# A weight load split around the first gather, and half a filling product more, in a routed feed-forward kernel

**Profile.** The page is one execution under the profiler, slowest core; times in us unless marked ns, Lnnn a source line. Parts: engine busy times, 40 slices in busy tenths (PEclk is TensorE's granted clock), DMA queues, the critical chain, the costliest instruction groups (busy, mean ns, idle before and its releaser), DMA issues.

```text
span 293.0 us, 6122 instructions
## 1 busy us (share of the span) xinstructions
PE 277.0 (95%) x1422; PEld 223.6 (76%) x1423; DVE 162.5 (55%) x360; ACT 145.1 (50%) x297; POOL 111.9 (38%) x90
## 2 busy tenths in 40 slices
PE   6999999999998999999999999989999999999960
PEld 3987888777776887886888888868888888788830
DVE  0893653988986977634534733873656533333410
ACT  3716524323575877546536544864666534343420
POOL 0000000002217157076683854374564565553430
PEclk9999999999999999999999999999999999999995
DMA  7995211104898999898597597597484765756252
GB/s 234 407 371 207 79 38 68 42 2 69 251 360 278 278 342 382 275 297 160 142 325 152 88 312 142 103 274 174 74 138 84 133 107 102 139 111 110 38 74 39
DMA packets 17587, 51.26 MB, mean 175 GB/s; under 512 B 3552, under 2 KB 3552, under 8 KB 17504
## 3 DMA queue, kind: packets, MB, share of 16 engines
q0 software_dynamic: 9824, 22.88, 40.3%
q1 hardware_dynamic: 7136, 25.81, 24.0%
q10 hardware_dynamic: 576, 2.10, 1.8%
HBM read 36.02 MB, written 16.85 MB: 180 GB/s over the span
## 4 chain that ended last, share of the span: by engine, by line
PE 54%; DMA 18%; DVE 9%; issue 8%; ACT 4%; POOL 3%; POOLq 1%; ACTq 0%; DVEq 0%
PE bank L955 15%; PE bank L957 14%; PE bank L956 14%; DMA out_rows<-o_sb,row_i 11%; DMA xg<-y_rows,row_i 5%; PE bank L1043 4%; PE bank L948 3%; ACT w_hi L436 2%; POOL out_rows L1228 2%; DMA xT<-x_t 2%; PE bank L1020 2%; DVE lane_hot L788 2%; PE bank L981 1%; DVE w_lo L654 1%; DVE z_lo L805 1%
## 5 line engine op out<-in xcount | busy, mean ns | idle before, releaser
L1228 POOL DMA_INDIRECT out_rows<-o_sb,row_i x38 | 63.1, 1661 | 69.1 <-ACT o_sb L473 37.6
L955 PE MATMUL bank<-w_hi,x_hi 128*128 (+1 forms) x152 | 63.1, 415 | 0.3 <-issue 0.3
L957 PE MATMUL bank<-w_hi,x_lo 128*128 (+1 forms) x152 | 59.5, 391 | 0.0
L956 PE MATMUL bank<-w_lo,x_hi 128*128 (+1 forms) x152 | 59.4, 390 | 0.0
L654 DVE TENSOR_TENSOR w_lo<-raw,w_hi (+1 forms) x72 | 45.4, 686 | 7.6 <-ACT w_hi L436 6.6
L1211 POOL DMA_INDIRECT xg<-y_rows,row_i x40 | 41.2, 1029 | 22.0 <-DVE row_w L819 7.9
L459 ACT ACTIVATE bcond<-bank 128x256 f32<-128x256 f32 x46 | 17.7, 386 | 54.8 <-PE bank L957 54.7
L473 ACT COPY o_sb<-bank 128x512 f32<-128x512 f32 x46 | 26.9, 584 | 32.8 <-PE bank L957 32.8
L436 ACT CAST w_hi<-raw (+1 forms) x72 | 39.6, 618 | 2.6 <-issue 2.6
L825 DVE SCALAR_TENSOR_TENSOR acond<-bank,row_w,bcond 128x256 f32<-128x256 f32 x38 | 18.4, 484 | 39.8 <-ACT bcond L459 38.8
L805 DVE TENSOR_TENSOR z_lo<-bank,z_hi 128x256 fp32r<-128x256 f32 x46 | 19.4, 421 | 36.7 <-ACT z_hi L463 35.0
(11 more groups left out here) (154 smaller groups left out, 382.0 us busy)
## 6 DMA issues: line engine op xcount, KB each, us to landing
raw<-weights SPq DMA_DIRECT2D x24, 768.0 KB, 7.6
y_rows<-y_sb SPq DMA_DIRECT2D x8, 256.0 KB, 2.0
out_rows<-o_sb POOLq DMA_DIRECT2D x8, 256.0 KB, 7.7
xT<-x_t ACTq DMA_DIRECT2D x3, 512.0 KB, 7.7
xg<-y_rows,row_i POOLq DMA_INDIRECT x40, 4.5
out_rows<-o_sb,row_i POOLq DMA_INDIRECT x38, 5.0
xT<-x_t SPq DMA_DIRECT2D x1, 512.0 KB, 7.3
wcond<-cond_w SPq DMA_DIRECT2D x1, 512.0 KB, 9.4
```

The source lines that it names most:

```text
L955: mm(acc, hi(c), wh(c), start=(c == 0), stop=False)
L956: mm(acc, hi(c), wl(c), start=False, stop=False)
L957: last = mm(acc, lo(c), wh(c), start=False, stop=(c == of - 1))
L1228: pool.indirect_dma_start(out=out, out_offset=bass.IndirectOffsetOnAxis(ap=row_i[:, b:b + 1], axis=0), in_=o_sb[:, b % OUTS], in_offset=No ...
```

**Old kernel.**

- time, median of 3: 294.13 us (292.78 to 294.87)
- profiled execution, its span: 294.81 us, 293.0 us
- TensorE / VectorE / ScalarE busy: 277.0 (95%) / 162.5 / 145.1 us
- filling products: from 1.47 us, 3.78 us for two products (four matmuls of 512 columns)
- fourth entry's load: issued from 79.53 us, 10.8 us to landing
- ScalarE's first piece of the fourth entry: 99.01 us
- DMA, 87 to 91 us; 93 to 97 us; 99 to 101 us: 435 and 356; 184 and 187; 320 GB/s

**Computes.**

```
y = x @ W.T + 2 * sum_e gates[e] * ((x @ A[e].T) @ B[e].T)      # gates: top 2 of 8, softmax
scores = sigmoid(y @ gate_w.T) + bias                           # top 4 of 16, normalised: cw
out = sum_e (silu(y @ Wg[e].T) * (y @ Wu[e].T) * cw[:, e]) @ Wd[e].T
out += silu(y @ Sg.T) * (y @ Su.T) @ Sd.T
return x + out
```

**Modification.** The load of the fourth entry is issued in two parts: its first half where the whole load was, its second half after the first gather has landed, ahead of the wait for the split of entry 1 and the fifth entry's load. TensorE multiplies 256 more columns of zeros ahead of the h stage.

```diff
-            def load(n, place):
+            def load(n, place, halves=(0, 1)):
                 row = sp.value_load(table[0:1, ROW, bass.ds(n, 1)], min_val=1, max_val=E)
-                for a in range(0, WROW, HALF * PIECE):
+                for half in halves:
+                    a = half * HALF * PIECE
                     sp.dma_start(raw[:, place * WROW + a:place * WROW + a + HALF * PIECE],
...
             sp.wait_ge(w_split, 1)
-            load(RAWS, 0)
+            load(RAWS, 0, halves=(0,))
             entries = sp.value_load(entry_count[0:1, 0:1], min_val=TOPK + 1, max_val=ENTRIES)
             for n in range(1, RAWS):
                 announce(n, 0)
 
             sp.wait_ge(gathered[0], 16)
+            load(RAWS, 0, halves=(1,))
             sp.wait_ge(w_split, 2)
             load(RAWS + 1, 1)
             announce(0, 1)
...
-            def keep_busy(products):
+            def keep_busy(products, columns=512):
                 for _ in range(products):
-                    mm(psR[:], zero[:, 0:P], zero[:, 0:512], start=True, stop=True)
+                    mm(psR[:, 0:columns], zero[:, 0:P], zero[:, 0:columns], start=True, stop=True)
 
             pe.wait_ge(zero_ready, 1)
             keep_busy(2)
+            keep_busy(1, 256)
```

**Predicted.** The prediction took TensorE to bound the kernel, busy 277.0 us of a 293.0 us span. Its terms, 0.7 + 1.2 - 0.6 = 1.3 us of gain, gave 292.8 us, range 291.3 to 294.5 us.

**After the run.** New time over old: 1.0189, so slower.

The changed kernel takes 299.99 us (median of six, 299.85 to 300.21), the kernel before, measured beside it, 294.5 us (292.78 to 295.82): a ratio of 1.0189, 95% interval 1.0161 to 1.0218, so about 5.5 us slower. Ratios leave out executions more than 1.5% above the fastest of the same kernel, medians do not, so a ratio need not be the quotient of two medians. The profiled execution took 300.08 us with a span of 298.2 us, 5.2 us more than before.

The account below looks back on a forecast made before the run.

Parts of the forecast that it names:

- TensorE bounds the kernel, and only its waits count: Whole kernel: TensorE is busy 277.0 of 293.0 us, so only a TensorE wait shortened or made can move the end.
- The opening gains 0.7 us: Before the first stage: half a product more closes TensorE's 1.00 us idle gap and raises the clock earlier; gain 0.7 us.
- the first gather comes in time, 1.2 us: First gather, read at 92.94 us after TensorE idled 1.28 us: holding back half the fourth entry's load gains 1.2 us.
- 0.6 us are given back at the fifth gather: Fifth gather, already 0.17 us of waiting: the held half falls among later transfers on queues full from 99 us; loses 0.6 us.
- The slower end: Held half lands after ScalarE wants it (99.01 us); ScalarE's pieces, evacuation and fifth gather slip 3 us: 295.3 us.

**Why the prediction was wrong.**

It said 292.8 us, 291.3 to 294.5; the change takes 299.99 us against 294.5. TensorE was ahead by what was forecast until block 3, and then lost four times as much in one step, at the fifth gather.

- *TensorE bounds the kernel, and only its waits count.* That held: the loss is one wait of TensorE, 5.37 us for the fifth gather, and the work at half the clock behind it. After that step TensorE was 5.61 us later than before, and the span ended 5.2 us later.
- *The opening gains 0.7 us, because the clock is up from the start of the first stage.* The pace was as forecast: its first 16 matmuls took 2.09 us instead of about 3.65, and a wait of 0.81 us for gh then took about half of it back. That it was the clock is read from the pace alone, as the granted clock is given as 1.00 there before and after the change. The size was 0.41 us at the first gather; alone, the filling product gave 294.11 us against 294.48, which can't be told from nothing.
- *With half of the fourth entry's load held back the first gather comes in time, 1.2 us.* Right: TensorE no longer waited, where it had waited 1.28 us. At block 3's transpose of z it was 1.91 us ahead. That this is the 1.9 us of the two gains together is luck: 0.41 us came from the opening and 1.50 us here.
- *0.6 us are given back at the fifth gather.* This step failed: 7.52 us were given back there, 5.20 us of them wait. The prediction looked for trouble only where the DMA was already full, from 99 us on, and gave the held 768 KB no price in the stretch just behind the first gather, where they were issued. In the kernel before, the weights' queue moved only 0.10 MB between 90 and 96 us, and GpSimd's queue used that gap to move 1.17 MB of gathers and adds. The change put 0.85 MB of weights into the gap, and GpSimd's queue got 0.76 MB. The time that the hold freed ahead of the gap was worth little: the DMA engines were 0.55 and 0.61 busy in 88 to 92 us, where little but GpSimd's gathers was in flight, issued 1.4 to 1.8 us apart. The fifth gather, behind the adds in GpSimd's queue, then took 12.66 us instead of 7.46.
- *The slower end would come from a late cast by ScalarE, at 295.3 us.* (With 3 us in place of the 0.6 the terms give 295.2.) It named the right transfer, the fifth gather, but the wrong way to it. The chain of work does lead from this cast over the evacuation and an add to the fifth gather's issue, but ScalarE began the fourth entry's cast at 97.09 us, 1.92 us earlier than before and with no wait for the weights, and the gather was issued 1.92 us earlier. It was slow after its issue.
- *Not in the sum at all:* the clock. TensorE left the wait at a granted clock of 0.50, and it was still 0.76 over 118 to 120 us. That cost 2.3 us in the step; with five filling products put into the wait the clock stayed at 1.00 and the kernel took 298.15 us, 1.84 us less.

The main cause, then: weights moved into the stretch in which the gathers and adds behind the first gather drain, and made the fifth gather 5.2 us slower (12.66 us instead of 7.46). The number that shows it: with the held half and the fifth entry's load cut to 4% of their bytes, all else in place, the fifth gather took 6.9 us, TensorE did not wait for it, and the kernel took 292.62 us. The held half's bytes are not the whole of it: with them alone cut the kernel took 297.57 us, because the fifth entry's load, which waits for the same first gather, is issued 1.3 to 1.7 us earlier as well and fills the gap. With the filling product alone, the load whole as before, one execution of 297.44 us issued the fifth entry's load 0.75 us earlier than the kernel before, and there the fifth gather took 10.28 us; it took 10.24 us in an execution with the held half's bytes cut. So some 2.8 of the 5.2 us go with the earlier load of the fifth entry and some 2.4 with the held half, an estimate from single executions. The fifth entry's load alone was not held back, so the two parts are not separated by a run. Before the change the fifth gather was already at the edge (0.17 us of waiting in the profiled execution).

How the two queues share shows in the changed kernel from 98 to 110 us, while both have work in flight: the weights' queue moved 531 packets and GpSimd's 528, as the profile counts them, but 2.87 and 0.97 MB. GpSimd's packets are a third as large, so one for one they carry a third of the bytes. The Trainium skill's page "DMA: Bandwidth & Descriptors", section "Queues, rings and completion order", says that each DMA engine takes turns between the queues that have work for it, a packet at a time; the nearly equal counts agree with it.

The Trainium skill's page "TensorE: Matmul & The Clock Gate", section "Loop structure matters more than you think", says that a long wait for a DMA ahead of a matmul leaves it at the lower clock; the granted 0.50 behind the wait of 5.37 us agrees.

**What to carry to other kernels.**

A gap in one DMA queue may be what another queue lives on: before a transfer is moved out of the way of one wait, look at which queue drains in the place where it goes, and at the transfers further back in that queue, not only at the first. And look at what an earlier landing sets off: here the fifth entry's load waits for the first gather, and a faster first gather pulled that load forward too. A wait that the profile shows at 0.17 us is no slack: what TensorE gains ahead of it can turn into waiting there. And a wait of several microseconds on TensorE can also cost what follows it at half the clock.

**What the runs showed of the hardware that was not expected.**

- Two waits of nearly the same length ended differently: after 2.99 us of waiting, in the run with the filling product alone, the granted clock was 0.50 in the stretch 114 to 116 us; after 2.94 us, in the run with the held half left out, it was 1.00 from 112 to 116 us (products 0.23 us apart). Without its wait, the step took 6.59 us in the first and 5.03 us in the second. So about 3 us of waiting cost 1.6 us more in one execution and nothing in the other.
- DMA time freed early was not used: in 88 to 92 us gathers of 128 rows, issued 1.4 to 1.8 us apart by GpSimd, kept the 16 engines only 0.55 to 0.61 busy, at 153 to 169 GB/s.
